# Cross-attention scores made twice, as score tiles and as transposed score tiles, in 64-row matmul tiles

## The chip, the cores and the metric

The kernel runs on one core of a Trainium2 chip. The metric is the device time of one execution in microseconds (us). TensorE is PE in the profile (its weight loads PEld), VectorE is DVE, ScalarE is ACT, GpSimd is POOL, and SP only issues DMAs.

## The reference

32 sequences of 128 tokens with 128 features attend to 32 contexts of 128 tokens with 256 features, in 8 heads of 16 features; then every token goes through 2 of 8 experts.

```python
k, v = split(src @ W_src.T + b_src)          # 32 x 128 x (8 heads of 16), times src_mask
q = (layernorm(x) @ W_tgt.T + b_tgt) * mask
scores = einsum('bthd,bshd->bhts', q, k) / 4
scores = where(src_mask == 0, -inf, scores)
o = einsum('bhts,bshd->bthd', softmax(scores), v)
x = x + tanh(g0) * (concat(layernorm(x), o) @ W_out.T + b_out)
probs = softmax(layernorm(x) @ router_w.T); topv, topi = top_k(probs, 2)
x = x + tanh(g1) * sum over the 2 experts of topv * (gelu(xn @ w1[e]) @ w2[e])
```

## The kernel before

The program has two halves. The first walks the 32 sequences in steps (g, k): 8 groups g of 4 sequences, one sequence a step, and five more groups of steps in which the last groups drain. A step works on several sequences at once, each at another stage: `LAG_PROJ`, `LAG_SCORE`, `LAG_PV`, `LAG_O` say how many steps after its turn a sequence is projected, scored, multiplied with the values, normalised. `LAG_OUT`, `LAG_ROUTE`, `LAG_SEND` do the same for the work of a whole group: output projection, routing to experts, and the indirect DMAs (POOL, L538) that send its rows to the experts' queues in memory. The second half runs 71 slots of 128 rows through the experts (L1192 to L1214) and adds the results up.

The order of work is written out by hand, one instruction stream for each engine, joined by semaphores. PE's step is: transpose of the normalised x (L1051), scores (L1064), transposes of o (L1078), transposes of the probabilities (L1087), projections of keys, queries, values and x (L1098 to L1104), probabilities times values (L1142). Four pieces of group work stand between: at k=0 the transposes L1072 and L1113, at k=1 the output projection L1120, at k=2 the router L1129, at k=3 five small matmuls that rank the picks (L1153 to L1161).

For a sequence, ACT writes the keys (`kT`, L619) and values (L622) out of PSUM, DVE the queries (`qT`, L963, two halves of 64 rows), POOL the block-diagonal keys `kblk` (L524: eight copies of the keys, each with one head's rows left), and SP adds the mask's penalty to a spare row of `kblk` by two DMAs (L420). A score matmul of 128 rows by 512 columns gives four heads. DVE takes the row maximum out of PSUM (L917) and subtracts it (L946), ACT takes the exponential (L639, or L635 with the maximum as bias), PE transposes the eight heads of probabilities (L1087), ACT copies them out of PSUM (L608), and they are multiplied with the values. The values have a column of ones, which gives the softmax's sum; DVE divides by it (`on`, L929).

## Time and profile before

| | |
|---|---|
| median of 3 runs | 432.82 us (432.81 to 433.08) |
| profiled execution | 432.27 us, its span 430.4 us |
| steps, start to the first expert slot | 0 to 255.7 us |
| expert slots | 255.7 to 402 us |
| sums and output | 402 to 430.4 us |
| PE, DVE, ACT, POOL busy | 79%, 62%, 47%, 58% of the span |

The profiled execution spends 1.9 us outside its span. A busy share is a mean over stages that have different limits, so the stages are read one by one. Each f32 product appears in the trace as two matmul instructions, here called pieces; a transpose is one piece. A piece's duration includes the time until its result is out, and pieces overlap, so what a piece costs PE is read from the distance of starts.

### The profile page before, as it was taken

The page shows a single profiled execution, that of the slowest core. Times are in us where ns is not written, and L with a number is a line of the kernel's source. Part 1 is how long each engine was busy: PE and PEld are TensorE (multiplying, and loading weights), DVE is VectorE, ACT ScalarE, POOL GpSimd, SP SyncE. Part 2 cuts the span into 40 slices and gives each one's busy share as a digit, 9 for nine tenths or more (in the row PEclk, how much of TensorE's full clock was granted, in tenths as well). Part 3 has the DMA queues.
Part 4 walks back from the last instruction along what each step waited for, and adds up shares of the span by engine and source line. Part 5 has one row for each costly group of instructions (what it writes and reads, how often), then busy time and mean ns, then how long its engine had stood idle before and what let it go on. Part 6 is the DMA issues. An engine that isn't in the chain of part 4 may idle for free.

```text
span 430.4 us, 10251 instructions
## 1 busy us (share of the span) xinstructions
PE 338.8 (79%) x2818; PEld 283.2 (66%) x2819; DVE 265.8 (62%) x981; ACT 201.7 (47%) x498; POOL 249.8 (58%) x302
## 2 busy tenths in 40 slices
PE   1799999998989989897853029889889899899600
PEld 1667676765767667585542019889889899898600
DVE  2778798999999899989754802333333333333254
ACT  3176757676666766665612204434334344344200
POOL 2744454445958778576667834566565565665600
PEclk9999999999999999999955558999999999999955
DMA  7204330202131111012811231221222222222099
GB/s 216 83 28 133 124 116 27 75 28 76 52 86 38 50 37 44 19 41 63 229 44 37 88 82 43 64 67 55 56 71 55 64 59 61 63 64 60 17 289 296
DMA packets 41472, 34.42 MB, mean 80 GB/s; under 512 B 5205, under 2 KB 37335, under 8 KB 41441
## 3 DMA queue, kind: packets, MB, share of 16 engines
q1 hardware_dynamic: 32898, 23.49, 19.4%
q0 software_dynamic: 4320, 8.47, 5.9%
q10 hardware_dynamic: 4224, 2.10, 1.6%
q8 instruction: 14, 0.23, 0.2%
q14 instruction: 16, 0.13, 0.1%
HBM read 22.35 MB, written 12.01 MB: 80 GB/s over the span
## 4 chain that ended last, share of the span: by engine, by line
PE 50%; DVE 21%; issue 13%; DMA 6%; POOL 4%; SPq 2%; ACT 2%; DVEq 1%; POOLq 0%; ACTq 0%
PE ps_score L1202 15%; PE ps_proj L1214 7%; PE ps_o L1214 7%; PE ps_score L1064 5%; DVE rowmax L917 3%; PE ps_pT L1087 3%; DMA maskbc<-picked 2%; DVE prob L946 2%; POOL rows L538 2%; DVE qT L963 2%; DMA maskrow<-mask 1%; PE ps_o L1142 1%; PE ps_proj L1102 1%; PE ps_proj L1098 1%; DVE x2n L981 1%
## 5 line engine op out<-in xcount | busy, mean ns | idle before, releaser
L524 POOL TENSOR_TENSOR kblk<-kT,tables 128x1024 f32<-128x1024 f32 x32 | 60.6, 1894 | 45.5 <-ACT kT L619 45.4
L570 POOL DMA_INDIRECT picked<-yo,xg x71 | 70.6, 994 | 11.8 <-POOL pscratch L561 11.6
L1202 PE MATMUL ps_score<-xt,w1c 128*128 128x128 f32 x568 | 77.2, 280 | 0.0
L538 POOL DMA_INDIRECT rows<-xr,posi x64 | 63.7, 995 | 16.1 <-issue 14.7
L1202 PEld LDWEIGHTS ps_score<-xt,w1c 128*128 128x128 f32 x568 | 70.6, 196 | 0.0
L1064 PE MATMUL ps_score<-kblk,qT 128*128 128x512 f32 x128 | 62.2, 603 | 3.6 <-ACT prob L635 2.4
L688 ACT ACTIVATE probT<-ps_score 128x512 f32<-128x512 f32 x71 | 42.4, 597 | 46.7 <-PE ps_score L1202 46.7
L561 POOL TENSOR_TENSOR pscratch<-minus_half 1x1 f32<-1x1 f32 x95 | 23.6, 248 | 59.7 <-DVE yo L1027 53.8
L608 ACT ACTIVATE probT<-ps_pT 128x512 f32<-128x512 f32 x64 | 34.7, 595 | 35.9 <-PE ps_pT L1087 35.9
L917 DVE TENSOR_REDUCE rowmax<-ps_score 128x4 f32<-128x512 f32 x64 | 41.9, 684 | 5.0 <-PE ps_score L1064 4.1
L1019 DVE COPY w1c<-w1s 128x512 f32 x71 | 31.7, 447 | 18.6 <-PE ps_score L1202 9.8
L1027 DVE TENSOR_SCALAR yo<-ps_proj,xg 128x128 f32<-128x128 f32 x36 | 12.6, 351 | 47.8 <-PE ps_proj L1214 47.8
L639 ACT ACTIVATE prob<-prob 128x512 f32<-128x512 f32 x56 | 33.9, 630 | 10.5 <-DVE prob L946 9.8
L1214 PE MATMUL ps_proj<-w2s,probT 128*128 x288 | 38.3, 276 | 0.0
L1027 DVE TENSOR_SCALAR yo<-ps_o,xg 128x128 f32<-128x128 f32 x35 | 12.3, 351 | 41.0 <-PE ps_o L1214 41.0
L1064 PEld LDWEIGHTS ps_score<-kblk,qT 128*128 128x128 f32 x128 | 22.5, 200 | 22.3 <-issue 11.3
L1214 PE MATMUL ps_o<-w2s,probT 128*128 x280 | 37.0, 275 | 0.0
L946 DVE TENSOR_TENSOR prob<-ps_score,rowmax 128x512 f32<-128x512 f32 x56 | 36.1, 681 | 0.0
L1214 PEld LDWEIGHTS ps_proj<-w2s,probT 128*128 128x128 f32 x288 | 35.3, 193 | 0.1
L1214 PEld LDWEIGHTS ps_o<-w2s,probT 128*128 128x128 f32 x280 | 34.1, 192 | 0.0
L1087 PE MATMUL ps_pT<-ident,prob 128*128 128x128 f32 x256 | 33.2, 273 | 0.0
L1192 PE MATMUL ps_xT<-ident,xg 128*128 128x128 f32 x36 | 10.6, 293 | 25.5 <-DMA xg<-rows 15.3
(133 smaller groups left out, 609.9 us busy)
## 6 DMA issues: line engine op xcount, KB each, us to landing
xg<-rows SPq DMA_DIRECT2D x71, 65.0 KB, 1.8
ctxs<-ctxT SPq DMA_DIRECT2D x32, 128.0 KB, 2.2
xs<-x SPq DMA_DIRECT2D x8, 256.0 KB, 2.9
w1s<-w SPq DMA_DIRECT2D x4, 512.0 KB, 3.5
w2s<-w SPq DMA_DIRECT2D x8, 256.0 KB, 4.9
w1s<-picked SPq DMA_DIRECT2D x4, 512.0 KB, 5.8
maskbc<-picked SPq DMA_DIRECT2D x4, 512.0 KB, 9.4
out<-xs ACTq DMA_DIRECT2D x8, 256.0 KB, 6.6
```

The lines of the kernel that those rows point to most:

```text
L524: nc.gpsimd.tensor_tensor(kblk[:, r, :, :], kT[:, r, :].unsqueeze(1).broadcast_to([128, HEADS, T]), headmask.unsqueeze(2).broadcast_to([12 ...
L538: nc.gpsimd.indirect_dma_start(out=rows, out_offset=bass.IndirectOffsetOnAxis(ap=posi[:, i, pick, b:b + 1], axis=0), in_=xr[:, i, pick, b, ...
L570: nc.gpsimd.indirect_dma_start(out=picked, out_offset=bass.IndirectOffsetOnAxis(ap=xg[:, r, D + 1:D + 2].bitcast(I32), axis=0), in_=yo[:, ...
L608: nc.scalar.activation(flat(probT[:, r, HALF * h:HALF * (h + 1), :]), ps_pT[h][:, :], ACT.Copy).then_inc(s_pTs, 1)
L639: last = nc.scalar.activation(flat(p), flat(p), ACT.Exp, scale=SCALE)
L688: nc.scalar.activation(hid[:, i, :, :], heads(ps_score[i][:, :]), ACT.Gelu).then_inc(f_gelu, 1)
L917: nc.vector.tensor_reduce(rowmax[:, r, HALF * h:HALF * (h + 1)], heads(ps_score[h][:, :]), AX.X, ALU.max).then_inc(s_max, 1)
L946: nc.vector.tensor_tensor(prob[:, r, HALF * h:HALF * (h + 1), :], heads(ps_score[h][:, :]), rowmax[:, r, HALF * h:HALF * (h + 1)].unsqueeze(2)
L1064: nc.tensor.matmul(ps_score[h][:, :], qT[:, r, h, :], flat(kblk[:, r, HALF * h:HALF * (h + 1), :]), start=True, stop=True).then_inc(s_sc, 1)
L1087: last = nc.tensor.transpose(ps_pT[h][:, j * T:(j + 1) * T], prob[:, r, HALF * h + j, :], ident[:, :])
L1202: last = nc.tensor.matmul(ps_score[i][:, c * 128:(c + 1) * 128], w1c[:, i, c * 128:(c + 1) * 128], xt[:, (r - LAG_UP) % XRING, :], start=T ...
L1214: last = nc.tensor.matmul(ps_y[i][:, 0:D], hid[:, i, c, :], w2s[:, e, c, :].rearrange("p o d -> p (o d)"), start=(c == 0), stop=(c == HCH ...
```

## The change

The scores are made twice. First as before, token by source (`ps_ts`), for the row maximum alone: two matmuls with 64 rows each (four heads each, rows 0 to 63 and 64 to 127), and two of one row that add the penalty `pen` (bf16). Then transposed, source by token (`ps_st`): two matmuls of 64 rows with the roles exchanged (`kT` stationary, block-diagonal queries `qblk` moving), and eight matmuls of 128 by 128 (f32r) that take off the row maximum, which is the stationary operand as a column broadcast, times minus the identity. One exponential of 1024 columns (ACT, with the penalty as bias) writes the transposed probabilities. The subtraction on DVE, the transposes of probabilities and their copies are gone. ACT writes `kblk` with four activations straight out of PSUM (scale `headcol`, bias `kbias`); POOL writes `qblk`, half the size of the old `kblk`, and `pen`. SP's penalty DMAs are gone. The queries are one DVE instruction of 128 rows.

The first scores come 5 steps after a sequence's turn, one sooner than before, the second ones 6. Four buffers of keys and queries are kept. The step loop is unrolled. The picks are placed (`place_picks`) at the start of the next group's step 0, labels and positions later in that step; the sends move from k=0 to 2 to k=1 to 3; ACT's copies `xr` move from k=3 to k=1. PE waits for the tables before its first step (the mask's transpose).

```diff
-LAG_SCORE = 6
+LAG_SCORE = 5
+LAG_ST = 6
 LAG_PV = 7
-SENDS = (range(0, 3), range(3, 6), range(6, 8), range(0))
+SENDS = (range(0), range(0, 3), range(3, 6), range(6, 8))
+KQ = 4
...
         # POOL
-                    pool.wait_ge(s_k, n + 1)
-                    wait(pool, s_sc, 2 * (n - 1))
                     nc.gpsimd.tensor_tensor(
-                        kblk[:, r, :, :], kT[:, r, :].unsqueeze(1).broadcast_to([128, HEADS, T]),
-                        headmask.unsqueeze(2).broadcast_to([128, HEADS, T]),
-                        ALU.mult).then_inc(s_kb, 1)
+                        qblk[:, r, :, :], qT[:, r, :].unsqueeze(1).broadcast_to([128, HALF, T]),
+                        headcol[:, :].unsqueeze(2).broadcast_to([128, HALF, T]), ALU.mult).then_inc(s_qblk, 1)
...
         # ACT
-                    for h in range(2):
-                        act.wait_ge(s_pT, 2 * n + (h + 1))
-                        nc.scalar.activation(flat(probT[:, r, HALF * h:HALF * (h + 1), :]),
-                                             ps_pT[h][:, :], ACT.Copy).then_inc(s_pTs, 1)
+                    act.wait_ge(s_st, n + 1)
+                    nc.scalar.activation(
+                        probT[:, r, :, :].rearrange("p (i a) t -> p i (a t)", a=2),
+                        ps_st[:, :].rearrange("p (i c) -> p i c", c=2 * T), ACT.Exp, scale=SCALE,
+                        bias=pencol[:, bass.ds(n, 1)]).then_inc(s_exp, 1)
...
+                    for j in range(HALF):
+                        last = nc.scalar.activation(
+                            kblk[:, (k - LAG_PROJ) % KQ, j, :], ps_proj[:, 0:T], ACT.Identity,
+                            scale=headcol[:, j:j + 1], bias=kbias[:, j:j + 1])
+                    last.then_inc(s_kblk, 1)
...
         # DVE
+                G = group(g, LAG_SEND)
+                if k == 0 and G is not None:
+                    place_picks(G)
-                        nc.vector.tensor_reduce(rowmax[:, r, HALF * h:HALF * (h + 1)],
-                                                heads(ps_score[h][:, :]), AX.X, ALU.max
-                                                ).then_inc(s_max, 1)
+                    nc.vector.tensor_reduce(
+                        rowmax[:, (k - LAG_SCORE) % KQ, :],
+                        ps_ts[:, :].rearrange("p (h s) -> p h s", h=HEADS), AX.X,
+                        ALU.max).then_inc(s_max, 1)
...
         # PE
+                    pe.wait_ge(s_max, n + 1)
+                    pe.wait_ge(s_qblk, n + 1)
+                    wait(pe, s_exp, n)
+                    for h, rows_of in enumerate(ROWS):
+                        nc.tensor.matmul(ps_st[:, 512 * h:512 * (h + 1)], kT[rows_of, r, :],
+                                         qblk[rows_of, r, :, :], start=True, stop=False)
+                    for h in range(HEADS):
+                        last = nc.tensor.matmul(ps_st[:, h * T:(h + 1) * T],
+                                                rowmax[:, r, h:h + 1].broadcast_to([128, 128]),
+                                                negident[:, :], start=False, stop=h % HALF == HALF - 1)
...
+                    for h, rows_of in enumerate(ROWS):
+                        nc.tensor.matmul(ps_ts[:, 512 * h:512 * (h + 1)], qT[rows_of, r, :],
+                                         kblk[rows_of, r, :, :], start=True, stop=False)
+                    for h, rows_of in enumerate(ROWS):
+                        first = 64 * h
+                        last = nc.tensor.matmul(
+                            ps_ts[:, 512 * h:512 * (h + 1)], ones_b[first:first + 1, :],
+                            pen[first:first + 1, bass.ds(n * T, T)].unsqueeze(1).broadcast_to([1, HALF, T]),
+                            start=False, stop=True)
-                        for j in range(HALF):
-                            last = nc.tensor.transpose(ps_pT[h][:, j * T:(j + 1) * T],
-                                                       prob[:, r, HALF * h + j, :], ident[:, :])
```

PE's rows of one step at k=2, before:

```order
L1051 MATMUL ps_xT<-ident,xn 128x128
L1064 MATMUL ps_score<-kblk,qT 128x512 x2
L1078 MATMUL ps_o<-ident,oT 128x128 x2
L1087 MATMUL ps_pT<-ident,prob 128x128 x8
L1098 MATMUL ps_proj<-ctxs,wts 128x128 x2
L1100 MATMUL ps_proj<-xnT,wts 128x128
L1102 MATMUL ps_proj<-wts,ctxs 128x128 x2
L1104 MATMUL ps_proj<-wout_g,xnT 128x128
L1129 MATMUL ps_tail<-wts,x2nT 128x128 x4
L1142 MATMUL ps_o<-probT,vals 32x128 x8
```

and with the change:

```order
L1021 MATMUL ps_xT<-ident,xn 128x128
L1030 MATMUL ps_st<-qblk,kT 128x512 x2
L1033 MATMUL ps_st<-negident,rowmax 128x128 x8
L1047 MATMUL ps_ts<-kblk,qT 128x512 x2
L1051 MATMUL ps_ts<-pen,ones_b 128x512 x2
L1067 MATMUL ps_o<-ident,oT 128x128 x2
L1077 MATMUL ps_proj<-ctxs,wts 128x128 x2
L1079 MATMUL ps_proj<-xnT,wts 128x128
L1081 MATMUL ps_proj<-wts,ctxs 128x128 x2
L1083 MATMUL ps_proj<-wout_g,xnT 128x128
L1108 MATMUL ps_tail<-wts,x2nT 128x128 x4
L1121 MATMUL ps_o<-probT,vals 32x128 x8
```

The transposed scores of the sequence before the last one now stand ahead of the first scores, and only the transposes of o and the projections stand between the first scores and the product with the values.

DVE's rows at the end of a group's step 3 and the start of the next step 0 with the change (`x2n`: the second layer norm; `place`: where the picks go; `rowmax`: the row maximum; `on`: the normalised output; `qT`: the queries):

```order
L931 SCALAR_TENSOR_TENSOR qT<-ps_proj,wts,maskbc 128x128 [waits s_st,s_v,s_rt]
L936 TENSOR_TENSOR xs<-ps_proj,xs 128x128 [waits s_xb]
L948 TENSOR_SCALAR x2n<-xs,nm,rs 128x128 [waits s_x2Tp,s_xr,s_nm2,s_rs2]
L948 TENSOR_SCALAR x2n<-xs,nm,rs 128x128 x3
L830 TENSOR_TENSOR place<-ps_tail,regions 128x32 [waits s_rank]
L901 TENSOR_REDUCE rowmax<-ps_ts 128x8 [waits s_st,s_sc]
L911 RECIPROCAL rsum<-ps_o 128x8 [waits s_on,s_o]
L914 TENSOR_TENSOR on<-ps_o,rsum 128x128 [waits s_onTp,s_rsum]
```

Before, the placing, the labels and the positions stood ahead of x2n in step 3; the placing now stands right behind x2n, and labels and positions follow the next step's queries.

## Rows read from the trace of the kernel before

**Rows 1.** Stages; PE, PEld, DVE, ACT, POOL busy us (x instructions), clock, DMA share, GB/s

```profile
28.10:48.80 20.70, 20.22 (x177) 14.57 (x174) 16.40 (x48) 14.46 (x41) 10.05 (x8) 1.00 0.39 124
48.80:70.90 22.10, 21.57 (x188) 15.90 (x184) 18.41 (x61) 15.08 (x42) 11.01 (x9) 1.00 0.27 79
70.90:95.30 24.40, 23.32 (x206) 17.28 (x202) 23.34 (x88) 16.19 (x43) 11.21 (x9) 1.00 0.15 46
95.30:121.20 25.90, 23.84 (x207) 17.35 (x204) 24.45 (x101) 17.37 (x45) 19.93 (x20) 1.00 0.21 62
...
172.60:198.40 25.80, 23.67 (x206) 17.41 (x204) 23.10 (x89) 15.94 (x42) 18.34 (x18) 1.00 0.10 30
198.40:255.70 57.30, 23.44 (x164) 16.87 (x164) 35.59 (x188) 16.82 (x34) 37.78 (x47) 0.66 0.32 94
```

**Rows 2.** Chain that ended last, 30 to 50 us: start, us, what

```profile
32.58 0.57 PE ps_o L1142 x16
33.15 0.26 PE ps_xT L1051
33.41 1.72 PE ps_score L1064 x4
35.35 0.87 PE ps_pT L1087 x8
36.23 0.45 PE ps_proj L1098 x4
```

**Rows 3.** Timeline of PE, one step: start, us, what

```profile
28.10 0.33 PE L1051 MATMUL ps_xT<-ident,xn 128*128 128x128 f32 x1
...
32.51 0.65 PE L1142 MATMUL ps_o<-probT,vals 128*32 128x128 f32 x16
33.08 0.33 PE L1051 MATMUL ps_xT<-ident,xn 128*128 128x128 f32 x1
```

**Rows 4.** What PE waited for, 95.3 to 198.4 us: total, times, longest

```profile
PE ps_o L1142 <- DVE on L929: 4.1, 4, 1.1
PE ps_tail L1072 <- DVE place L847: 3.1, 4, 1.0
```

**Rows 5.** Groups by line, 95.3 to 198.4 us: busy, mean ns of one, idle before

```profile
L1142 PE MATMUL ps_o<-probT,vals 128*32 128x128 f32 x256 | 10.3, 278 | 4.1 <-DVE on L929 4.1
L917 DVE TENSOR_REDUCE rowmax<-ps_score 128x4 f32<-128x512 f32 x32 | 20.6, 683 | 0.1
L946 DVE TENSOR_TENSOR prob<-ps_score,rowmax 128x512 f32<-128x512 f32 x30 | 19.4, 681 | 0.0
L963 DVE SCALAR_TENSOR_TENSOR qT<-ps_proj,wts,maskbc 64x128 f32<-64x128 f32 x32 | 11.1, 348 | 2.5 <-ACT vals L622 1.1 <-DVE tw L825 0.5 <-PE ps_score L1064 0.3
L639 ACT ACTIVATE prob<-prob 128x512 f32<-128x512 f32 x29 | 17.8, 630 | 8.6 <-DVE prob L946 8.1
L608 ACT ACTIVATE probT<-ps_pT 128x512 f32<-128x512 f32 x32 | 17.4, 594 | 18.7 <-PE ps_pT L1087 18.7
L524 POOL TENSOR_TENSOR kblk<-kT,tables 128x1024 f32<-128x1024 f32 x17 | 32.2, 1892 | 17.0 <-ACT kT L619 16.8
```

**Rows 6.** Timeline, small bf16 matmuls of the ranking

```profile
146.63 0.22 PE L1157 MATMUL ps_tail<-sel_b,ones_b 128*128 128x24 bf16 x3
```

**Rows 7.** Timeline, row maximum to the product with the values

```profile
203.22 1.27 DVE L917 TENSOR_REDUCE rowmax<-ps_score 128x4 f32<-128x512 f32 x2
204.65 0.29 DVE L929 TENSOR_TENSOR on<-ps_o,rsum 128x128 f32<-128x128 f32 x1
205.08 0.65 PE L1142 MATMUL ps_o<-probT,vals 128*32 128x128 f32 x16
205.68 1.96 PE L1064 MATMUL ps_score<-kblk,qT 128*128 128x512 f32 x4
206.89 1.48 DVE L917 TENSOR_REDUCE rowmax<-ps_score 128x4 f32<-128x512 f32 x2 [0.76 <-PE ps_score L1064]
```

**Rows 8.** Timeline, ACT behind a projection, and four activations of one head

```profile
141.28 1.12 ACT L635 ACTIVATE prob<-ps_score,nmax 128x128 f32<-128x128 f32 x4
145.62 0.39 PE L1104 MATMUL ps_proj<-wout_g,xnT 128*128 128x128 f32 x2
146.05 0.37 ACT L619 ACTIVATE kT<-ps_proj,wts 128x128 f32<-128x128 f32 x1 [0.63 <-PE ps_proj L1104]
146.31 0.27 ACT L622 ACTIVATE vals<-ps_proj 128x128 f32<-128x128 f32 x1
```

**Rows 9.** Timeline of DVE, statistics of the next group's x at k=0

```profile
156.80 0.29 DVE L714 BATCH_NORM_STATS2 st<-xs 128x6 f32 x1
...
158.20 0.16 DVE L722 TENSOR_SCALAR ve<-mv 128x4 f32<-128x4 f32 x1
```

**Rows 10.** Timeline, the start

```profile
9.42 0.42 PE L1051 MATMUL ps_xT<-ident,xn 128*128 128x128 f32 x1
10.92 2.28 DVE L742 TENSOR_SCALAR maskrow<-maskrow 1x4096 f32<-1x4096 f32 x1 [0.97 <-DMA maskrow<-mask]
```

**Rows 11.** Timeline, one group of the drain

```profile
217.31 0.19 DVE L847 TENSOR_TENSOR place<-ps_tail,regions 128x32 f32<-128x32 f32 x1
218.39 1.12 DVE L981 TENSOR_SCALAR x2n<-xs,nm,rs 128x128 f32<-128x128 f32 x4
219.56 1.11 PE L1113 MATMUL ps_tail<-ident,x2n 128*128 128x128 f32 x4 [0.82 <-DVE x2n L981]
```

More of the change, by code:

```diff
@@ L59 @@
 NOWHERE = 1 << 20
-SENDS = (range(0, 3), range(3, 6), range(6, 8), range(0))
-LATE_MAX = (2,)
+SENDS = (range(0), range(0, 3), range(3, 6), range(6, 8))
+KQ = 4
 def each_step(eng, body):
-    for g in range(STEADY):
-        for k in range(GROUP):
-            body(g, k)
-    with eng.Fori(STEADY, GROUPS) as g:
-        for k in range(GROUP):
-            body(g, k)
-    for g in range(GROUPS, DRAINED):
+    for g in range(DRAINED):
         for k in range(GROUP):
@@ L289, in gated_cross_attention_moe @@
         s_pen = sem("s_pen")
-        s_penal = [sem(f"s_penal{i}") for i in range(2)]
+        s_maskT = sem("s_maskT")
+        s_pencol = sem("s_pencol")
         s_late = sem("s_late")
@@ L451, in _ @@
             loads(GROUPS - 1, more=False)
-            for b in range(GROUP):
-                penalise(GROUP * (GROUPS - 1) + b, b % 2)
             for e in range(EXPERTS):
@@ L625, in step @@
                         ACT.Copy).then_inc(s_v, 1)
-                n = sequence(g, k, LAG_SCORE)
-                if n is not None:
-                    r = (k - LAG_SCORE) % 2
-                    for h in range(2):
-                        act.wait_ge(s_cen, 2 * n + (h + 1))
-                        p = prob[:, r, HALF * h:HALF * (h + 1), :]
-                        if h == 1 and k in LATE_MAX:
-                            wait(act, s_pT, 2 * (n - 1))
-                            for j in range(HALF):
-                                last = nc.scalar.activation(
-                                    p[:, j, :], ps_score[1][:, j * T:(j + 1) * T], ACT.Exp,
-                                    scale=SCALE, bias=nmax[:, r, j:j + 1])
-                        else:
-                            last = nc.scalar.activation(flat(p), flat(p), ACT.Exp, scale=SCALE)
-                        last.then_inc(s_exp, 1)
                 G = group(g, LAG_ROUTE)
@@ L657, in step @@
                 G = group(g, LAG_ROUTE)
-                if k == 3 and G is not None:
+                if k == 1 and G is not None:
                     box, used = outbox(G)
@@ L968, in step @@
                     nc.vector.tensor_tensor(x1, ps_proj[:, 3 * T:4 * T], x1, ALU.add).then_inc(s_xo, 1)
-                G = group(g, LAG_ROUTE)
-                if k == 3 and G is not None:
-                    place_picks(G)
+                G = group(g, LAG_SEND)
+                if k == 0 and G is not None:
                     label(G)
@@ L1052, in step @@
                                         ident[:, :]).then_inc(s_xT, 1)
+                n = sequence(g, k, LAG_ST)
+                if n is not None:
+                    r = (k - LAG_ST) % KQ
+                    pe.wait_ge(s_max, n + 1)
[8 more added lines that the diff above has]
+                                                negident[:, :], start=False, stop=h % HALF == HALF - 1)
+                    last.then_inc(s_st, 1)
@@ L1053, in step @@
                 n = sequence(g, k, LAG_SCORE)
                 if n is not None:
-                    r = (k - LAG_SCORE) % 2
+                    r = (k - LAG_SCORE) % KQ
+                    pe.wait_ge(s_kblk, n + 1)
+                    pe.wait_ge(s_q, n + 1)
                     if isinstance(n, int) and n == 0:
-                        pe.wait_ge(s_ones, 2)
-                    pe.wait_ge(s_q, 2 * n + 2)
-                    pe.wait_ge(s_penal[r], 16 * (n - r) + 32)
-                    for h in range(2):
-                        wait(pe, s_exp if h == 1 and (k - 1) % GROUP in LATE_MAX else s_cen,
-                             2 * n + (h - 1))
-                        nc.tensor.matmul(ps_score[h][:, :], qT[:, r, h, :],
-                                         flat(kblk[:, r, HALF * h:HALF * (h + 1), :]),
-                                         start=True, stop=True).then_inc(s_sc, 1)
+                        pe.wait_ge(s_ones, 1)
@@ L1067, in step @@
+                    last.then_inc(s_sc, 1)
                 G = group(g, LAG_OUT)
@@ L1079, in step @@
                     last.then_inc(s_o, 1)
-                n = sequence(g, k, LAG_PV)
-                if n is not None:
-                    r = (k - LAG_PV) % 2
-                    for h in range(2):
-                        pe.wait_ge(s_exp, 2 * n + (h + 1))
-                        wait(pe, s_pTs, 2 * n + (h - 1))
-                        for j in range(HALF):
-                            last = nc.tensor.transpose(ps_pT[h][:, j * T:(j + 1) * T],
-                                                       prob[:, r, HALF * h + j, :], ident[:, :])
-                        last.then_inc(s_pT, 1)
                 n = sequence(g, k, LAG_PROJ)
```

141 lines of the change are left out of this document (68 added, 73 removed).

## The prediction

> **What bounds the kernel now.** I read the stages first, since the change touches only the steps, which end at 255.7 us. There are three kinds of stretch [rows 1]. From 28 to 48.8 us four steps run without group work, and PE is busy for 20.2 of 20.7 us. From 95 to 198 us four groups of four steps take 25.8 us each ((198.4 - 95.3)/4), and DVE is busy for 23 to 24.5 us of each. From 198.4 to 255.7 us the last groups drain, and no engine is full.
>
> Then I read what one step costs PE. In the chain [rows 2] the four pieces of two score matmuls take 1.72 us, 0.43 each; eight transposes take 0.87 us, 0.11 each; four pieces of a 128-column product 0.45 us, 0.11 each; and the 16 pieces L1142 0.57 us. Alone, one after the other, those 16 would take 1.76 us: they use four column tiles, and tiles work abreast. A full step is 4.98 us from L1051 to L1051 [rows 3]. The change of tile shape is also there: the last piece of L1142 starts at 32.51 + 0.65 - 0.28 = 32.88 us (0.28 is one piece's time to its result [rows 5]), the next transpose at 33.08, 0.2 us later where 0.11 is usual. A change of shape costs PE about 0.1 us.
>
> Group work adds 4 pieces (L1072), 4 (L1113), 8 (L1120) and 8 (L1129), at 0.11 us 2.6 us, and some 0.25 us for ranking. So PE has 4 x 4.98 + 2.9 = 22.8 us of work in the 25.8 us of a group, and 3.0 us idle. The waits name who makes it idle: DVE, by `on` ahead of L1142 and by `place` ahead of L1072 [rows 4]. **Before, PE is the bound of the early groups, and DVE of the later ones, with PE 12% behind.**
>
> **What the change takes off.** PE loses the old scores (1.72 us a step) and the transposes (0.87): 2.59 us a step. DVE loses the subtractions (seven of 0.68 us a group) and half of the query work (four of 0.35), some 6.2 us a group [rows 5]; its 24 us become about 18, and it no longer bounds. The one maximum over 1024 columns is priced as the two of 512. ACT loses the copies (8 x 0.59 us) and exponentials (7 x 0.63 and 4 x 0.28), 10.2 us; it gains four exponentials of 1024 columns (priced as two copies, 1.2 us) and 16 activations for `kblk` at 1.12/4 = 0.28 us [rows 5, 8], 9.3 us. It stays at 17 of 26 us. POOL's 1.89 us becomes half; `pen` gives back perhaps 1.3 us a group. SP's penalty DMAs are covered now by the steps between keys and scores; I take nothing for them. Unrolling I also cost at nothing: the groups around the loop's back edge take the same 25.8 us.
>
> **What it adds on PE**, for each step:
> - first scores, 64 rows a matmul: the trace has no row tiles. If two tiles work abreast as the column tiles do, half of 1.72, 0.86 us; one after the other, 1.72. I take 0.86, by the nearest row, L1142.
> - transposed scores: the same, 0.86 us.
> - penalty, two bf16 matmuls of one row and 512 columns: between 0.03 us (the distance of the small bf16 pieces, (0.22 - 0.17)/2, [rows 6]) and 0.43 (an f32 piece of 512). I take 0.21.
> - eight f32r products of 128 columns: between 0.03 us each [rows 6] and 0.22 (an ordinary f32 product, two pieces). I take one 4-byte piece of the same shape, 0.11: 0.88 us.
> - five new changes of shape (into and out of the two 64-row pairs, the one-row pair, and on to the transposes): between 0 and 0.15 us each, taken at 0.1 from rows 2 and 3: 0.5 us.
>
> The sum is 3.31 us, **0.72 us more than what is taken off**. Rows 2 and 3 show the price of a shape change only where the column width changes. If row tiles changed for nothing, 0.5 us a step would go, 14 us over 28 steps, and the time would be 429 us. The Trainium skill, TensorEngine Tiling (Array Packing), Tiling Modes, says that changing the tiling mode, not just the tile, drains the engine; by that rule all five count. The trace agrees where it can, at L1142.
>
> **Waits that it brings.** The product with the values waits for `on`, which DVE makes after the row maximum. From the start of a maximum to the product DVE and PE take 205.08 - 203.22 = 1.86 us, and a maximum starts 0.2 us after PE has streamed its scores (the second ends at 208.37 and so starts at 207.69; the scores' last piece has its result at 207.64 and has streamed 0.28 - 0.11 = 0.17 earlier) [rows 7]. From the start of the penalty to the product is then 0.21 + 0.21 + 1.86 = 2.28 us. PE has between them only 0.21 + 0.1 + 0.22 + 12 x 0.11 + 0.1 = 1.97 us, as the transposes of probabilities are gone from there: 0.3 us of waiting in each step without group work between (all of an early group, k=3 of a full one). At k=1 DVE comes late: it makes queries after the projection's ACT work, then label and position, then statistics of 1.6 us [rows 9]; I take 0.6 us there. Full groups wait 0.9 us.
>
> The new short cut in the lags holds: behind the projection's end (146.01) ACT needs 0.3 us for the keys' start, 1.12 for `kblk`, 0.27 for values [rows 8], and DVE 0.35: 2.1 us, while PE has the product with the values, the next transpose and the transposed scores ahead of the first scores, 0.67 + 0.11 + 1.94 = 2.7 us. In the first four steps nothing fills this; PE also waits for the tables, which come under one semaphore with the load that ends a wait of DVE at 10.92 us, where PE's first transpose was at 9.42 [rows 10]. I put the start at +2.5 us.
>
> In the drain x2n no longer follows placing, label and position: 1.1 us in each of two groups [rows 11]. The last scores have a shorter way as well. I take -3 us.
>
> **The sum.** A step's PE work is 5.70 us, four 22.8.
> - 28.1 to 48.8 us: 22.8 + 4 x 0.3 = 24.0 for 20.7, +3.3.
> - 48.8 to 70.9: 22.8 + 1.3 (L1072, L1120) + 2 x 0.3 = 24.7 for 22.1, +2.6.
> - 70.9 to 95.3: 22.8 + 2.9 + 0.9 = 26.6 for 24.4, +2.2.
> - four full groups: 26.6 for 25.8, +0.8 each, +3.2.
> - start +2.5, drain -3.
> Together +10.8 us: 432.3 + 10.8 = **443 us**. The profiled execution (432.27) stands 0.1% under the median (432.82), so no correction is made. A difference under 0.2% (0.9 us) a measurement of this kernel cannot tell from none.
>
> **The rivals.**
> 1. *Faster: the f32r products cost half.* With one pass over 128 columns instead of a piece's two halves, 0.055 us each, PE has 0.44 us a step less; new shape changes at 0.05 us take 0.25 more. The net step is then +0.03, and DVE's relief is a gain: 28 to 49 us +0.5, the next two groups -0.8, full groups 20.0 + 2.9 + 0.9 = 23.8 for 25.8, -8.0, start and drain as before: 424 us. The change turns faster where the f32r piece costs under 0.06 us (10.8/(8 x 28) = 0.05 less than 0.11). For it: half of the idle time of PE comes from DVE. Against it: the trace has no 4-byte piece under 0.11 us. 24%.
> 2. *Tiles overlap only in part.* If the second tile's first piece starts one piece late, a pair takes three slots of 0.43 instead of two: +0.86 us a step, 28 steps, 467 us. The 16 pieces L1142 speak against it. 8%. The Trainium skill, TensorE: Matmul & The Clock Gate, Part 3, gives 3.07 times for four row tiles instead of four; as an estimate from that figure a pair would take 1.12 us and the time be 458 us. No run here shows row tiles.
> 3. *Tiles do not overlap at all*, so that the change does not do what it says: 1.72 + 0.21 us a step more, 497 us. 4%.
> 4. *DVE stays the bound*: where it is late by 0.7 us more in the three busier steps of each of five groups, +10, 454 us. Its 18 of 26 us speak against it. 5%.
> 5. *No change*: rivals 1 and the forecast mixed, 431.9 to 433.7 us. 5%.
>
> **The numbers.** My forecast, slower with PE as the bound, has 54%, and by itself 434 to 454 us (f32r pieces from 0.08 to 0.15, shape changes from 0.05 to 0.15). The range takes in rivals 1, 2 and 4 and leaves out rival 3 and the tails: 422 to 467 us. Faster has rival 1, 24%; same 5%; slower the rest, 71%.
>
> **What would show it.** Right: PE's starts in the two 64-row pairs come two at a time and a pair takes 0.86 us; f32r pieces 0.11 us apart; 0.2 us at each change of shape; steps of 6.0 us from about 30 us on, groups of 26.6; DVE under 75% busy there; L1121 waits for `on`. Wrong: f32r pieces 0.06 us apart and groups under 25.8 us (rival 1), pairs of 1.3 or 1.7 us (2, 3), or PE waiting for DVE or ACT for more than 2 us a group.

## The result, and the profile after

The changed kernel takes **467.2 us** (median of 10 runs, 465.4 to 469.9) where the kernel before takes 433.07 (10 runs, 432.0 to 435.3): a ratio of 1.078, interval 1.075 to 1.082, 34 us slower. The forecast was 443 us, the upper end of its range 467. The direction was right, and the size was missed by a factor of three.

The profiled execution took 469.85 us with a span of 468.0. The first product of its first expert slot starts at 294.69 us, 38.0 later than before (256.69); from there to the end it takes 173.3 us, where it took 173.7. So the whole loss lies in the steps. Runs of one kernel differ by some us with the granted clock: the ten here lie at 465.4 to 466.0 us (mean clock 0.930 to 0.932) or at 468.4 to 469.9 (0.914 to 0.924), the profiled execution with the second, and the one profiled below of the kernel with keys from SBUF and without products lies 5.8 us over its median. The stages of the changed kernel, with the columns of [rows 1]:

```profile
11.50:36.80 25.30, 20.43 (x112) 13.14 (x111) 8.07 (x32) 10.30 (x29) 6.23 (x7) 0.87 0.12 38
36.80:63.10 26.30, 24.43 (x201) 15.22 (x197) 10.34 (x32) 15.58 (x42) 7.21 (x8) 1.00 0.31 101
63.10:92.10 29.00, 27.16 (x212) 17.24 (x209) 12.42 (x45) 15.92 (x43) 8.23 (x9) 0.94 0.19 55
92.10:120.40 28.30, 27.04 (x230) 17.90 (x226) 17.50 (x76) 17.87 (x47) 8.23 (x9) 1.00 0.13 39
...
177.90:207.80 29.90, 28.61 (x228) 19.44 (x227) 18.64 (x83) 17.66 (x46) 16.70 (x20) 0.94 0.12 36
...
236.20:293.80 57.60, 22.38 (x165) 15.79 (x162) 30.13 (x176) 12.84 (x26) 38.76 (x50) 0.63 0.17 53
```

Three early groups take 26.3, 29.0 and 28.3 us instead of 20.7, 22.1 and 24.4, and the full groups 28.3 to 29.9 instead of 25.8. DVE has fallen to 17 to 20 us in a full group, as reckoned, and no longer bounds. PE is busy nearly throughout, for 24 to 29 us of each of these groups. Where the sum went wrong shows in its waits (total, times, longest), over the whole span:

```profile
PE ps_ts L1047 <- POOL pen L513: 12.7, 8, 4.2
...
PE ps_tail L1013 <- DMA maskn<-mask: 1.9, 1, 1.9
```

The first of the two has no place in the prediction. It occurs once in each of the 8 groups, always at k=1. One of them, on all engines (start, us, what):

```profile
69.33 1.50 ACT L614 ACTIVATE kblk<-ps_proj,kbias,headcol 128x128 f32<-128x128 f32 x4
70.70 0.30 ACT L619 ACTIVATE vals<-ps_proj 128x128 f32<-128x128 f32 x1
71.09 0.35 DVE L931 SCALAR_TENSOR_TENSOR qT<-ps_proj,wts,maskbc 128x128 f32<-128x128 f32 x1 [2.50 <-ACT vals L619]
71.52 1.04 POOL L504 TENSOR_TENSOR qblk<-qT,headcol 128x512 f32<-128x512 f32 x1 [4.46 <-DVE qT L931]
72.64 0.62 POOL L513 TENSOR_SCALAR pen<-maskbc 128x512 bf16<-128x512 f32 x1
73.52 1.70 PE L1047 MATMUL ps_ts<-kblk,qT 64*128 64x512 f32 x4 [1.55 <-POOL pen L513]
76.17 1.06 PE L1077 MATMUL ps_proj<-ctxs,wts 128*128 128x128 f32 x4
```

`pen` needs only the mask, 0.62 us of work that could be done at any time. But it is written in the step k=0 that projects the group's first sequence, behind `qblk`, and the next step, k=1, needs it. POOL works in order, so `pen` stands behind four activations, the values, the queries and `qblk`. The stall ends 0.26 us after `pen` does. The last row shows the second half of the cost: four projection pieces take 1.06 us where 0.61 is usual. Behind this wait and behind that at 188.4 us the granted clock fell to the lower of its two levels for 3.4 us; behind the other five at k=1 from 46 to 219 us it did not:

```profile
72.00:76.00 4.00, 2.48 (x8) 0.75 (x9) 1.47 (x11) 1.11 (x1) 2.40 (x4) 0.74 0.00 0
76.00:80.00 4.00, 4.00 (x41) 3.56 (x39) 1.43 (x3) 1.72 (x6) 0.00 (x0) 0.83 0.10 31
```

One step of PE, without a wait for `pen`, to be read against [rows 3]:

```profile
143.26 0.33 PE L1021 MATMUL ps_xT<-ident,xn 128*128 128x128 f32 x1
143.52 1.13 PE L1030 MATMUL ps_st<-qblk,kT 64*128 64x512 f32 x4
144.57 1.11 PE L1033 MATMUL ps_st<-negident,rowmax 128*128 128x128 f32 x8
145.61 1.13 PE L1047 MATMUL ps_ts<-kblk,qT 64*128 64x512 f32 x4
146.68 0.39 PE L1051 MATMUL ps_ts<-pen,ones_b 1*128 1x512 bf16 x2
146.99 0.44 PE L1067 MATMUL ps_o<-ident,oT 128*128 128x128 f32 x2
147.27 0.61 PE L1077 MATMUL ps_proj<-ctxs,wts 128*128 128x128 f32 x4
...
148.38 0.39 PE L1083 MATMUL ps_proj<-wout_g,xnT 128*128 128x128 f32 x2
148.92 0.64 PE L1121 MATMUL ps_o<-probT,vals 128*32 128x128 f32 x16
```

From the distances of the starts: each 64-row pair 1.05 and 1.07 us (forecast 0.86), the eight products 1.04 (0.88), the penalty 0.31 (0.21). The forecast kept 0.5 us apart for five changes of shape. Everything new from the end of L1021 to the projections takes 3.63 us against 3.31.

The start, in three parts: PE, then POOL, then one stretch with the columns of [rows 1]. PE's four pieces at 22.3 us take 1.22 us where 0.61 is usual, and stand 0.21 us apart instead of 0.11, which is called half speed below. The granted clock of that stretch is 0.50; it had fallen at 19.3 us, while PE stood waiting, and rose at 26.2:

```profile
15.13 0.42 PE L1021 MATMUL ps_xT<-ident,xn 128*128 128x128 f32 x1
19.80 2.08 PE L1047 MATMUL ps_ts<-kblk,qT 64*128 64x512 f32 x4 [4.25 <-POOL pen L513]
...
22.34 1.22 PE L1077 MATMUL ps_proj<-ctxs,wts 128*128 128x128 f32 x4
```

```profile
17.91 1.04 POOL L504 TENSOR_TENSOR qblk<-qT,headcol 128x512 f32<-128x512 f32 x1 [4.51 <-DVE qT L931]
19.04 0.61 POOL L513 TENSOR_SCALAR pen<-maskbc 128x512 bf16<-128x512 f32 x1
```

```profile
19.40:26.10 6.70, 6.30 (x21) 3.88 (x23) 2.07 (x10) 0.79 (x3) 1.48 (x3) 0.50 0.00 0
```

### The profile page after: what moved, and what is told of

The parts are those of the page before. It is cut to its first block, busy times and chain, and to the rows that moved or that the text cites. A ratio compares the mean times of both kernels' runs of the same rounds, so it can differ in the third digit from the quotient of the medians.

```text
span 468.0 us, 10045 instructions
## 1 busy us (share of the span) xinstructions
PE 372.0 (79%) x3011; PEld 290.7 (62%) x3012; DVE 216.4 (46%) x854; ACT 207.3 (44%) x506; POOL 224.5 (48%) x309
## 4 chain that ended last, share of the span: by engine, by line
PE 51%; issue 21%; POOL 15%; DMA 5%; DVE 4%; SPq 2%; ACT 2%; POOLq 0%; DVEq 0%; ACTq 0%
PE ps_ts L1181 14%; PE ps_proj L1193 7%; PE ps_o L1193 7%; POOL rows L525 6%; PE ps_ts L1047 4%; POOL qblk L504 4%; PE ps_st L1030 3%; PE ps_st L1033 3%; DMA maskbc<-picked 2%; POOL xs L535 2%; PE ps_proj L1077 2%; DMA maskn<-mask 1%; PE ps_proj L1081 1%; PE ps_o L1121 1%; PE ps_tail L1108 1%
## 5 line engine op out<-in xcount | busy, mean ns | idle before, releaser
L504 POOL TENSOR_TENSOR qblk<-qT,headcol 128x512 f32<-128x512 f32 x32 | 33.3, 1039 | 113.4 <-DVE qT L931 113.4
L1181 PE MATMUL ps_ts<-xt,w1c 128*128 128x128 f32 x568 | 77.3, 280 | 0.0
L1181 PEld LDWEIGHTS ps_ts<-xt,w1c 128*128 128x128 f32 x568 | 70.7, 196 | 0.1
L670 ACT ACTIVATE probT<-ps_ts 128x512 f32<-128x512 f32 x71 | 42.4, 597 | 46.8 <-PE ps_ts L1181 46.8
L901 DVE TENSOR_REDUCE rowmax<-ps_ts 128x8 fp32r<-128x1024 f32 x32 | 39.1, 1223 | 29.1 <-PE ps_ts L1051 29.0
L1047 PE MATMUL ps_ts<-kblk,qT 64*128 64x512 f32 x128 | 37.7, 664 | 13.0 <-POOL pen L513 12.7
L614 ACT ACTIVATE kblk<-ps_proj,kbias,headcol 128x128 f32<-128x128 f32 x128 | 47.9, 461 | 0.0
L1033 PEld LDWEIGHTS ps_st<-negident,rowmax 128*128 128x128 f32 x256 | 30.9, 189 | 24.4 <-issue 24.4
L596 ACT ACTIVATE probT<-ps_st,pencol 128x1024 f32<-128x1024 f32 x32 | 35.7, 1114 | 15.3 <-PE ps_st L1033 15.3
L1030 PE MATMUL ps_st<-qblk,kT 64*128 64x512 f32 x128 | 36.5, 647 | 0.0
L1033 PE MATMUL ps_st<-negident,rowmax 128*128 128x128 f32 x256 | 35.4, 281 | 0.0
L1193 PEld LDWEIGHTS ps_o<-w2s,probT 128*128 128x128 f32 x280 | 34.1, 192 | 0.0
```

The lines of the kernel that those rows point to most:

```text
L504: nc.gpsimd.tensor_tensor(qblk[:, r, :, :], qT[:, r, :].unsqueeze(1).broadcast_to([128, HALF, T]), headcol[:, :].unsqueeze(2).broadcast_to ...
L596: nc.scalar.activation(probT[:, r, :, :].rearrange("p (i a) t -> p i (a t)", a=2), ps_st[:, :].rearrange("p (i c) -> p i c", c=2 * T), ACT ...
L614: last = nc.scalar.activation(kblk[:, (k - LAG_PROJ) % KQ, j, :], ps_proj[:, 0:T], ACT.Identity, scale=headcol[:, j:j + 1], bias=kbias[:, ...
L670: nc.scalar.activation(hid[:, i, :, :], heads(ps_score[i][:, :]), ACT.Gelu).then_inc(f_gelu, 1)
L901: nc.vector.tensor_reduce(rowmax[:, (k - LAG_SCORE) % KQ, :], ps_ts[:, :].rearrange("p (h s) -> p h s", h=HEADS), AX.X, ALU.max).then_inc( ...
L1030: nc.tensor.matmul(ps_st[:, 512 * h:512 * (h + 1)], kT[rows_of, r, :], qblk[rows_of, r, :, :], start=True, stop=False)
```

## The experiments

Twelve kernels ran, in three sets, each set beside the kernel before on the same chip (433.7, 433.1 and 432.6 us there). This table, worked out from the traces' first starts, splits the time to the first expert slot: the start (to the fifth sequence's L1021), three early groups, three full groups, and the rest to the first slot. All kernels from "both of these" down have the early pen.

| kernel | start | three early | three full | rest | median, us |
|---|---|---|---|---|---|
| before | 28.1 | 67.2 | 77.3 | 84.1 | 433.1 |
| forecast | 30.6 | 75.3 | 79.7 | 81.9 | 443 |
| after | 36.8 | 83.6 | 87.5 | 86.8 | 467.2 |
| pen early | 34.8 | 77.9 | 83.2 | 86.0 | 456.8 |
| placing back | 36.2 | 82.0 | 84.9 | 84.9 | 463.6 |
| both of these | 34.1 | 77.9 | 84.5 | 85.0 | 457.5 |
| pen early, keys by POOL | 33.4 | 77.9 | 81.7 | 85.8 | 454.1 |
| pen early, keys from SBUF | 30.7 | 77.9 | 81.2 | 86.0 | 453.1 |
| pen early, bf16 products | 33.5 | 72.7 | 80.3 | 84.1 | 447.3 |
| pen early, no products | 33.0 | 69.5 | 78.8 | 81.7 | 437.9 |
| keys from SBUF, bf16 products | 31.1 | 72.0 | 75.6 | 83.1 | 438.3 |
| keys from SBUF, no products | 32.7 | 63.3 | 68.5 | 79.3 | 416.0 |
| keys from SBUF, bf16 products and first scores | 28.8 | 63.3 | 70.3 | 79.8 | **418.3** |

My theory after the result was that the pen's place on POOL's queue costs 12.7 us of waits and some clock, and that PE's own pieces cost the rest. The rivals were the unrolled code, the moved placing, and an engine close behind PE.

**The pen, a group earlier.**

```diff
-                G = group(g, 1)
-                if k == 0 and G is not None:
+                G = group(g, 0)
+                if k == 2 and G is not None:
```

> The changed kernel (467 us), with POOL's penalty for a group written ten steps of queue earlier: in step (g, 2) of its own group instead of step (g+1, 0), where it stood behind the block-diagonal queries. Theory: PE's waits for it (12.7 us in all, 1.3 to 1.7 us at each k=1, 4.2 at the start) were a wait in a queue; 7 x 1.3 + 2 at the start go, and with them the stretches of 3.4 us at half clock that follow them in two groups (1.7 us each): 467 -> about 452 us. Rival: the wait only stood in for the queries and keys, which come from the same projection; PE then waits for ACT or DVE at the same place and the time stays within 3 us of 467.

Measured: 456.83 us, ratio 1.053 (1.049 to 1.057). The waits for `pen` are gone, and so are the two falls of the clock. The three early groups are 5.7 us shorter: the three waits there make 1.29 + 1.56 + 1.12 = 4.0 us, and 3.4 us at half speed the other 1.7. The theory holds with 10.4 of the 15 us expected, since another wait had stood behind the one for `pen` at the start:

```profile
PE ps_ts L1047 <- ACT kblk L614: 2.3, 1, 2.3
```

The view names `kblk`, but the queries come later, 0.1 us before these first scores (17.32 and 17.42 us). So at the start only 1.9 of the 4.25 us were the pen's, and PE's pieces there are still at half speed until about 24 us.

**The unrolled loop alone**, in the kernel before.

```diff
-    for g in range(STEADY):
-        for k in range(GROUP):
-            body(g, k)
-    with eng.Fori(STEADY, GROUPS) as g:
-        for k in range(GROUP):
-            body(g, k)
-    for g in range(GROUPS, DRAINED):
+    for g in range(DRAINED):
```

> The kernel before (433 us) with its step loop unrolled and nothing else. Theory: the unrolling is worth nothing, 433 +- 1 us. Rival: a longer program loads more code and some us of the 34 come from there: 436 us or more.

Measured: 432.68 us, ratio 0.997 (0.994 to 1.000). The unrolling costs nothing.

**Placing, labels, positions, sends and the `xr` copies where they stood before**, in the changed kernel.

```diff
-SENDS = (range(0), range(0, 3), range(3, 6), range(6, 8))
+SENDS = (range(0, 3), range(3, 6), range(6, 8), range(0))
...
-                G = group(g, LAG_SEND)
-                if k == 0 and G is not None:
-                    label(G)
+                G = group(g, LAG_ROUTE)
+                if k == 3 and G is not None:
+                    place_picks(G)
+                    label(G)
```

> The changed kernel with placing, labels and positions, the sends and the xr copies back in the steps where they were before. Theory: the drain is bound by POOL's sends, 24 in a row from the first drained group on, and the move delayed each group's positions behind x2n; moved back, the sends start about 1 to 2.5 us earlier and the time is about 465 us. Rival: in the full groups PE waits again for the placing at k=0 (3.1 us in four groups before), and the time is 469 us or more.

Measured: 463.58 us, ratio 1.070 (1.066 to 1.075). That looked like 3.6 us for the placing. The second set put it on top of the early pen:

> The kernel with the early pen (456.83 us), with placing, labels, positions and sends put back where they stood in the kernel before. Theory: the first send of the last group starts earlier, and the drain, bound by POOL's sends, takes 1.7 us less, as the kernel with that part alone showed in its drain (57.6 to 55.9); the wait for place in the first routed group (1.0 us) may go too: 454 to 455 us. Rival: the whole 3.6 us of that kernel comes from the placing: 453 us; or it came from the clock, which fell less there: 456 to 457 us.

Measured: 457.46 us, ratio 1.056 (1.049 to 1.064), no gain; of the expectations, the one that put the gain down to the clock comes nearest. The table shows two effects that cancel: the rest is 1.0 us shorter (85.0 for 86.0), and the full groups are longer (84.5 for 83.2), for DVE now comes late with `on`. The same view, first for the kernel with both, then with the early pen alone:

```profile
PE ps_o L1119 <- DVE on L911: 4.0, 4, 1.0
```

```profile
PE ps_tail L1061 <- DVE place L830: 1.0, 1, 1.0
PE ps_o L1121 <- DVE on L914: 0.8, 3, 0.3
```

In the first of these kernels, without the early pen, a full group takes 28.3 us as it does in the changed kernel: PE waits 1.0 us for `on` at k=0, and meanwhile `pen` gets ready. One wait took the place of the other. What its profiled execution won is the clock, which did not fall (1.7 us twice), and 1.9 us in the rest.

**Without the eight products**, which are left out here, so that the exponential takes scores without the row maximum subtracted; with the early pen.

```diff
-                    for h in range(HEADS):
-                        last = nc.tensor.matmul(ps_st[:, h * T:(h + 1) * T],
-                                                rowmax[:, r, h:h + 1].broadcast_to([128, 128]),
-                                                negident[:, :], start=False, stop=h % HALF == HALF - 1)
```

> As the first of these runs, and the eight f32r products of a step left out: the row maximum is still made and waited for, but not taken off, so the exponential is of the plain scores. Theory: PE is the bound, and a step gets shorter by all that they cost, 145.614 - 144.575 = 1.04 us, over some 28 steps 29 us less than the first run: about 423 us. Rival: DVE or ACT is right behind PE, and less than half of it shows, 438 us or more.

Measured: 437.87 us, ratio 1.010 (1.007 to 1.013): 19 us less than with the early pen, where 29 were expected. Neither theory nor rival came out as stated: two thirds of the products' price show, so something stands close behind PE. The trace names it (start, us, what):

```profile
55.21 1.50 ACT L614 ACTIVATE kblk<-ps_proj,kbias,headcol 128x128 f32<-128x128 f32 x4
56.58 0.30 ACT L619 ACTIVATE vals<-ps_proj 128x128 f32<-128x128 f32 x1
56.92 0.35 DVE L931 SCALAR_TENSOR_TENSOR qT<-ps_proj,wts,maskbc 128x128 f32<-128x128 f32 x1 [2.01 <-ACT vals L619]
57.37 1.13 PE L1043 MATMUL ps_ts<-kblk,qT 64*128 64x512 f32 x4 [0.35 <-issue]
```

The first scores start 0.1 us after the queries end, not after `kblk`. The queries lie in the same PSUM bank as the keys and values, and the program lets DVE read that bank only when ACT has finished with it (semaphore `s_v`); the four activations straight from PSUM hold it for 1.4 us longer. The Trainium skill, PSUM — Partial Sum Buffer, PSUM bank collisions raise a hardware error, says that ACT and DVE may not read one bank in the same rows at the same time; by that rule the program's wait has to stay as long as ACT reads. The trace shows only that the wait is kept, with the queries at 56.92 us behind the values' end at 56.88; no run takes it out.

**The same, with `kblk` made from the keys in SBUF, behind the values** (the products left out here as well).

```diff
-                                         bias=bkey)
+                                         bias=bkey).then_inc(s_kT, 1)
+                    wait(act, s_pv, n - 3)
+                    nc.scalar.activation(
+                        vals[:, (k - LAG_PROJ) % 4, :, 0:HD],
...
+                    act.wait_ge(s_kT, n + 1)
                     for j in range(HALF):
                         last = nc.scalar.activation(
-                            kblk[:, (k - LAG_PROJ) % KQ, j, :], ps_proj[:, 0:T], ACT.Identity,
-                            scale=headcol[:, j:j + 1], bias=kbias[:, j:j + 1])
+                            kblk[:, (k - LAG_PROJ) % KQ, j, :], kT[:, (k - LAG_PROJ) % KQ, :], ACT.Copy,
+                            scale=headcol[:, j:j + 1])
```

> The kernel without the eight products (437.87 us; they are left out here too, so the exponential takes scores without the maximum subtracted), with ACT copying keys and values out of PSUM first and making the four kblk pieces from the keys in SBUF afterwards. DVE may read the queries from that PSUM bank once ACT has read the values, which now comes four activations of 0.34 us earlier. Theory: without the products PE's first scores wait for the queries, which stand behind keys, kblk and values on ACT; the kblk then end the chain, about 0.45 us sooner than the queries did. Early steps go from 5.65 to 5.3 us, full groups of 25.4 us hardly move: 12 x 0.35 is 4, 433 us. Rival: ACT's whole work or DVE's placing sets the pace: 437 to 439 us.

Measured: 415.96 us, ratio 0.958 (0.952 to 0.965), 22 us less instead of 4. An early step of the profiled execution is 5.0 us, without a wait on PE:

```profile
47.82 0.33 PE L1023 MATMUL ps_xT<-ident,xn 128*128 128x128 f32 x1
48.08 1.13 PE L1032 MATMUL ps_st<-qblk,kT 64*128 64x512 f32 x4
49.05 1.02 PE L1045 MATMUL ps_ts<-kblk,qT 64*128 64x512 f32 x4
50.00 0.39 PE L1049 MATMUL ps_ts<-pen,ones_b 1*128 1x512 bf16 x2
...
52.82 0.33 PE L1023 MATMUL ps_xT<-ident,xn 128*128 128x128 f32 x1
```

The mechanism was right, its size was not. The way from the projections over ACT, DVE and the first scores to the next projections is a ring through every step, and it set the pace of the full groups too (25.4 us with it, 22.6 without), which I had expected hardly to move. These rows also price a change of shape: the two pairs follow each other here in the same shape, and take 0.97 and 0.95 us instead of 1.05 and 1.07.

**The products in bf16** (maximum and negated identity), with the early pen and everything computed.

```diff
-        negident = sb("negident", [128, 128], F32R)
+        negident = sb("negident", [128, 128], BF16)
...
-        rowmax = sb("rowmax", [128, KQ, HEADS], F32R)
+        rowmax = sb("rowmax", [128, KQ, HEADS], BF16)
```

> The kernel with the early pen (456.83 us), with the row maxima and the negated identity kept in bf16 instead of f32r, so that the eight products that subtract the maximum run in bf16; the maximum is rounded, the scores are not, and a softmax is the same for any shift. Theory: a product of 128 columns stands 0.111 us from the next because of its 4-byte weights, and in bf16 the eight stand 0.055 us apart: 0.45 us a step less. Without the products a step fell only from 6.24 to about 5.7 us and a full group from 27.4 to 25.4, so not all of it shows: 12 early steps give 5, four full groups 1.4 each, 446 us. Rival: 0.111 us is the time of 128 columns with any type, or another engine is the bound: 457 us.

Measured: 447.28 us, ratio 1.033 (1.026 to 1.040), 9.6 us less than with the early pen, where 11 were expected. The eight take 0.55 us instead of 1.04. A weight load of 128 columns takes 98 ns on average there, 189 ns in f32r.

**The ACT part undone: `kblk` by POOL from the keys in SBUF**, with the early pen.

```diff
+                    nc.gpsimd.tensor_tensor(
+                        kblk[:, r, :, :], kT[:, r, :].unsqueeze(1).broadcast_to([128, HALF, T]),
+                        headcol[:, :].unsqueeze(2).broadcast_to([128, HALF, T]), ALU.mult).then_inc(s_kblk, 1)
...
-                    for j in range(HALF):
-                        last = nc.scalar.activation(
```

> The kernel with the early pen (456.83 us), with kblk made by POOL from the keys in SBUF (one operation of 512 columns, about 1.04 us) instead of by ACT from PSUM: the ACT part of the change undone. Theory: with the products in place the keys and queries are off PE's path except at the start, where the first scores waited 2.3 us for them; there about 1 us is won: 456 us, and groups as they are (6.23 us an early step, 27.4 a full group). Rival: POOL, whose queue also holds qblk and the sends, becomes late, as it was with pen: over 460 us.

Measured: 454.09 us, ratio 1.046 (1.038 to 1.053), 2.7 us less: 1.4 at the start and 1.5 in the full groups. POOL did not become late. With the long products in place, writing the keys by ACT straight out of PSUM, ahead of the values, is itself a small loss; ACT from the keys in SBUF (next) does as well as POOL.

**The keys from SBUF, everything computed**, with the products in f32r, in bf16, and with the first scores in bf16 too. The last differs from the second by

```diff
-        kblk = sb("kblk", [128, KQ, HALF, T])
+        kblk = sb("kblk", [128, KQ, HALF, T], BF16)
+        qTb = sb("qTb", [128, KQ, T], BF16)
...
+                        qTb[:, (k - LAG_PROJ) % KQ, :], ps_proj[:, T:2 * T], bqry, maskbc[:, cols],
+                        ALU.add, ALU.mult)
+                    nc.vector.scalar_tensor_tensor(
```

> The early pen (456.83 us), and the kblk from the keys in SBUF behind the values; the products stay in f32r. Theory: with the long products ahead of them the first scores wait for the queries at the start only (2.3 us there), so an early step stays at 6.2 us and the groups at 27.4: 454 to 456 us. Rival: the queries held PE up in every step, as they did without products: 445 us or less.

Measured: 453.05 us, ratio 1.047 (1.044 to 1.050): 3.8 less, 1 us under the theory's range, with early groups unchanged at 77.9 us. So with f32r products the ring is not what early groups wait for. The full groups are 2.0 us shorter (81.2 for 83.2): PE's waits for `place` and `on` there, 1.0 and 0.8 us, are gone. The start of the profiled execution is 4.1 us shorter, but its wait only 0.7 (1.6 for 2.3); the rest is PE's speed, which rose by 17 us there and at 24 in the other, and no run shows that the edit made it rise.

> Nothing left out: the early pen, the kblk made by ACT from the keys in SBUF behind the values, and the eight products in bf16. Theory: each of the two costs is worth its own only when the other is gone, since both end at the first scores; an early step is the 4.99 us of the kernel without products plus 8 x 0.056 and two changes of shape of 0.1, 5.64 us; 28 steps at 0.65 over 416 us give 434, some of it hidden under waits for DVE's placing: 430 to 434 us. Rival: the gains do not add, since DVE or ACT binds: 440 us or more, the 447.3 of bf16 alone less the start.

Measured: 438.30 us, ratio 1.013 (1.010 to 1.016). Between theory and rival: the two gains more than add (3.8 and 9.6 off 456.8 would be 443.4), and the steps end at 261.8 us, 18.0 after those of the kernel without products (1.6 less in the start, 19.6 more behind it, for 28 x 0.65 = 18.2). The forecast of the median was too low, as it started from a median 5.8 us under the profiled execution whose rows it used. An early step is 5.75 us long, without a wait on PE.

> As the one before, and the first scores, which only give the row maximum, from keys and queries in bf16: one pass over 512 columns instead of two, 0.21 us a piece instead of 0.43, and DVE writes the queries a second time in bf16 (0.35 us). Theory: PE is the bound, 0.43 us a step less: 12 early steps 5, and half of it in 16 later steps, 3.5: 422 to 425 us, under the kernel before. Rival: the second query operation of DVE sits in the same chain ahead of the first scores and takes the gain back: 430 to 434 us.

Measured: **418.27 us, ratio 0.966 (0.964 to 0.969): faster than both kernels**, with nothing left out. The rows of its step, to be read against the 1.06 us that the first scores took in f32:

```profile
45.16 0.62 PE L1039 MATMUL ps_st<-negident,rowmax 128*128 128x128 bf16 x8
45.72 0.39 PE L1053 MATMUL ps_ts<-kblk,qTb 64*128 64x512 bf16 x2
46.04 0.39 PE L1057 MATMUL ps_ts<-pen,ones_b 1*128 1x512 bf16 x2
```

The first scores take 0.32 us, 0.74 less where 0.43 was expected. The expectation summed its own prices wrongly: two passes of 0.43 become one of 0.21, which is 0.65 less. The other 0.09 is a change of shape that costs 0.11 us here and 0.20 in f32; the one ahead of these scores is as long as before (0.15 us from the last product). An early step is 5.01 us, a full group 23.1 to 23.8, under the 25.8 of before:

```profile
28.80:48.90 20.10, 19.52 (x193) 12.34 (x189) 11.31 (x37) 14.58 (x43) 7.26 (x8) 1.00 0.42 132
...
115.90:139.30 23.40, 22.15 (x223) 14.97 (x219) 19.58 (x88) 16.79 (x46) 16.91 (x21) 1.00 0.24 70
```

> As the kernel with the first scores in bf16, and the tables and the mask by rows are loaded ahead of the broadcast mask. Theory: PE's first transpose no longer waits 1.5 to 2.2 us for the mask's load; the start is 1.5 us shorter, and the time 1.5 us under that kernel's. Rival: the loads behind them (context, broadcast mask) come as much later, and nothing changes.

```diff
-            sp.dma_start(maskbc[:, 0:M0], mask_v[:, 0:M0].broadcast_to([128, M0])).then_inc(s_mask0, 16)
             sp.dma_start(tables[:, :], tables_c).then_inc(s_tables, 16)
             sp.dma_start(maskn[:, :], mask).then_inc(s_tables, 16)
+            sp.dma_start(maskbc[:, 0:M0], mask_v[:, 0:M0].broadcast_to([128, M0])).then_inc(s_mask0, 16)
```

Measured: 417.40 us, ratio 0.964 (0.959 to 0.969), no difference from the one before. A miss, and not shown to be the rival's way: the first transpose comes 1.9 us earlier (9.33 for 11.24), but in this execution PE ran at half speed until about 21 us instead of 17, and the start ends at 29.3 instead of 28.8.

## Why the prediction missed the size

Sums and measurements, step by step, in the prediction's own order; the differences are those of the table, 27 us in all.

1. **"POOL's ... `pen` gives back perhaps 1.3 us a group"** is the step that failed. It was priced as busy time of an engine with room to spare (0.62 us in the trace); what counted was its place in POOL's order, behind `qblk`, and the step that needs it. Moving it is worth 12.2 us of span (468.0 to 455.8), 10.4 in the medians. The prediction's list of waits for the first scores had keys and queries, and left out the third operand.
2. **"The new short cut in the lags holds"** held only just, and failed at the start. The chain was reckoned at 2.1 us with 0.28 for an activation; they stand 0.34 apart, and the queries wait for the values, so that without products the first scores start 2.5 us behind the projection's end (54.91 to 57.37 us). With f32r products PE reaches them later, and the early groups lose nothing; three full ones lose 2.0 us, as DVE, whose queries come late, is late with `place` and `on` (83.2 us, 81.2 with the keys from SBUF). At the start PE stood 4.25 us for `pen`, or 2.3 for the queries once that was gone, and then ran on at half speed, to 26.2 us with `pen` late and to about 24 with it early; "+2.5" became +8.7.
3. **Five changes of shape at 0.1 us** were too cheap. Pairs at 0.86, products at 0.88 and the penalty at 0.21 are right as pure pieces: the pieces of two tiles start together, two at a time. But by the distances above there are six changes (0.10 into the first pair, then 1.05 - 0.86 = 0.19, 1.04 - 0.88 = 0.16, 1.07 - 0.86 = 0.21, 0.31 - 0.21 = 0.10, and 0.06 at the transposes of o), 0.82 us in all. That is 0.32 us a step more than forecast, 9 us over 28 steps. Part of it stands inside a pair: behind a change of shape the second pieces start 0.53 us after the first ones, and 0.42 after them where the pair ahead has the same shape. The Trainium skill, TensorEngine Tiling (Array Packing), Tiling Modes, says that a change of mode drains the engine; the trace agrees, by the 0.1 us that each pair sheds where the next has its shape. Rival 2, where the tiles overlap only in part, gave 467 us, by another mechanism than the one at work: no second tile starts late.
4. **"Full groups wait 0.9 us"** for `on`: at k=1 the wait for `pen` stands in the place of the 0.6 us, and the view of waits names none for `on` from 30 to 236 us. In the steps without group work between (seven of the twelve early ones, k=3 of a full group) L1121 starts 0.42 us after the last projection piece where 0.21 was usual: 0.2 us, forecast 0.3.
5. **Drain -3 us** became a loss. From the last L1021 to the first slot it takes 64.9 us instead of 63.6. `x2n` goes ahead, as forecast, but the picks are placed behind it, so POOL's sends come later, and from there they run without a break:

```profile
263.36 1.03 POOL L525 DMA_INDIRECT rows<-xr,posi  x1 [0.17 <-issue]
264.70 0.95 POOL L525 DMA_INDIRECT rows<-xr,posi  x1 [0.30 <-DVE topp L780]
...
289.43 0.96 POOL L525 DMA_INDIRECT rows<-xr,posi  x1 [0.30 <-issue]
```

The last send comes 59.7 us after the last L1021, 58.4 before, and 57.9 with the placing put back; in all three the first slot's product follows it by 5.2 to 5.3 us. So this stretch ends with the sends and not with `x2n`, and even with the placing put back it takes 63.1 us, 0.5 less than before where 3 were forecast.

Right were the direction, the relief of DVE and ACT, the price of the f32r pieces (0.111 us), the pairs side by side, and the unrolling at nothing. Once the first two steps are undone (pen early, keys from SBUF), the start is 30.7 us, for 30.6 forecast, but that close only because PE's speed rose early in that execution. What remains over the forecast in the three early groups, 77.9 for 75.3, is the shape changes (12 x 0.32 = 3.8 us) less 1.2 us of the waits for `on` (2.7 forecast, seven of 0.21 measured). Rival 1 wanted products at half the price; in bf16 they have it (0.056 us), and even with `pen` early and the keys from SBUF the time is then 438 us, not 424; its other condition, changes of shape at 0.05 us, no run met.

What stays open is why PE runs at full speed from 17 or 18 us on in some executions and from 21 to 26 in others. The wait for the first scores is longer in most of the late ones (2.3 to 4.25 us), but in four of the ten, the table-first kernel among them, it is 1.4 to 1.6, as in the early ones with keys from SBUF (1.6). In the changed kernel, and in two of those with 1.6 and 2.3 us, the granted clock had risen at 15 to 16 us and fell again for 3.4 to 6.8 us. From the start with keys from SBUF, 4.1 us shorter for 0.7 us less waiting, I estimate that it is worth about 3 us.

## What to carry to other kernels

Ask of every small operand that a change adds not only which engine makes it and how long, but what stands ahead of it on that engine's queue when its first reader comes, and write what depends on inputs alone a group early. When several engines read one PSUM bank in turn, the time that the first holds it is part of the next one's chain: copy out once and derive the rest from SBUF. Two costs that end at the same instruction hide one another, so removing either tells half; here bf16 products alone gave 9.6 us, the keys from SBUF alone 3.8, and the kernel without products gained 22 from the same move of the keys.

## What the runs showed that I had not expected

- Of seven stalls of 1.1 to 1.6 us on PE two were followed by about 3.4 us at the lower clock, a loss of 1.7 us each, more than the stall itself.
- f32r products of 128 columns stand 0.111 us apart and bf16 ones 0.056; the average weight loads are 189 and 98 ns.
- The pieces of two 64-row tiles start 7 ns apart, and such a pair of pieces takes 0.42 to 0.43 us where its neighbour has its shape, as one 128-row piece of 512 columns does: the second tile is free.
- Loading the tables earlier brought PE's first transpose 1.9 us forward and the median did not move; in the profiled execution PE stayed at half speed for longer.
